# Turning z and writing it to memory at the end of the node update, with other filling products

**Profile.** The page is one execution under the profiler, slowest core; times in us unless marked ns, Lnnn a source line. Parts: engine busy times, 40 slices in busy tenths (PEclk is TensorE's granted clock), DMA queues, the critical chain, the costliest instruction groups (busy, mean ns, idle before and its releaser), DMA issues. The chain is left out here.

```text
span 1071.1 us, 45089 instructions
## 1 busy us (share of the span) xinstructions
PE 980.1 (92%) x14537; PEld 757.8 (71%) x14537; DVE 838.9 (78%) x3110; ACT 803.6 (75%) x1229; POOL 515.1 (48%) x672
## 2 busy tenths in 40 slices
PE   1377999999999999999999987899999999999996
PEld 1146777777777777777777775577777777777776
DVE  8796888888888888888888877656666666666657
ACT  2566888888888888888888854577777777777744
POOL 5347766676666666676664022522222222222227
PEclk9998999999999999999999999899999999999988
DMA  8162212222121211221221142499999999999932
GB/s 212 37 101 45 48 41 42 44 41 43 40 44 40 43 41 42 42 43 41 42 40 33 35 138 75 139 285 305 302 307 299 307 304 304 305 304 302 303 114 60
DMA packets 156539, 142.76 MB, mean 133 GB/s; under 512 B 36780, under 2 KB 148677, under 8 KB 156401
## 3 DMA queue, kind: packets, MB, share of 16 engines
q1 hardware_dynamic: 140605, 119.51, 36.1%
q0 software_dynamic: 12560, 21.10, 9.5%
q10 hardware_dynamic: 3336, 1.66, 0.7%
HBM read 134.45 MB, written 7.78 MB: 133 GB/s over the span
## 5 line engine op out<-in xcount | busy, mean ns | idle before, releaser
L758 POOL DMA_INDIRECT g_rows<-h_dram,g_src x360 | 348.2, 967 | 163.8 <-issue 110.5
L844 DVE TENSOR_SCALAR hot_key<-iota,w_keys 128x294 bf16<-128x294 f16 (+4 forms) x1600 | 412.5, 326 | 12.2 <-DVE w_keys L840 0.4
L909 PE MATMUL ps_counts<-hot_key,hot_src 128*128 128x294 bf16 (+3 forms) x2240 | 298.7, 272 | 12.2 <-issue 11.6
L971 ACT CAST counts<-ps_counts 128x784 f16<-128x784 f32 x320 | 261.3, 817 | 31.7 <-PE ps_counts L909 28.9
L960 ACT ACTIVATE hot_src<-ps_wsq 128x640 bf16<-128x640 f32 x320 | 226.1, 707 | 69.7 <-DVE w_keys L840 49.4
L884 PE MATMUL ps_sums<-h,counts 128*128 128x194 bf16 x1960 | 254.1, 247 | 0.6 <-ACT parts L948 0.6
L1138 ACT ACTIVATE sums<-ps_square,low_bias 128x1024 f16<-128x1024 f32 x202 | 225.4, 1116 | 17.7 <-PE ps_square L1084 13.1
L909 PEld LDWEIGHTS ps_counts<-hot_key,hot_src 128*128 128x128 bf16 x2240 | 191.7, 98 | 60.2 <-issue 22.6
L1231 POOL TENSOR_TENSOR sums<-sums,zsrc 128x128 f32<-128x128 f32 x202 | 82.2, 407 | 273.9 <-DVE zsrc L1176 273.9
L884 PEld LDWEIGHTS ps_sums<-h,counts 128*128 128x128 f16 x1960 | 165.7, 97 | 39.7 <-ACT counts L971 0.8
L1092 PEld LDWEIGHTS ps_z<-zpart,sums 128*128 128x128 f16 x4848 | 139.1, 96 | 44.8 <-issue 38.1
(11 more groups left out here) (231 smaller groups left out, 806.9 us busy)
## 6 DMA issues: line engine op xcount, KB each, us to landing
et<-in_edge_attr_2x_dram SPq DMA_DIRECT2D x202, 512.0 KB, 4.7
square<-lows_dram SPq DMA_DIRECT2D x404, 5.0 KB
g_rows<-h_dram,g_src POOLq DMA_INDIRECT x360
w_rows<-rows_dram SPq DMA_DIRECT2D x320, 10.0 KB
h_dram<-h POOLq DMA_DIRECT2D x7, 339.5 KB, 8.5
lows_dram<-lows SPq DMA_DIRECT2D x5, 402.8 KB
rows_dram<-rows SPq DMA_DIRECT2D x4, 402.8 KB
out_dram<-tmp SPq DMA_DIRECT2D x3, 512.0 KB
```

The source lines that it names most:

```text
L758: pool.indirect_dma_start(g_rows[:, q % 2, c, :], None, m["h3_dram"], bass.IndirectOffsetOnAxis(g_src[:, q, c:c + 1].bitcast(U32), 0)).the ...
L844: last = nc.vector.tensor_scalar(hot_key[:, i % OS, AT[j]:AT[j + 1]], iota[:, lo * T:hi * T], float(i % KM * KS), keys[:, i % 2, j:j + 1], ...
L909: last = nc.tensor.matmul(ps_counts[i % BS][:, b, (lo - b * WB) * T:(hi - b * WB) * T], hot_src[:, i % OS, j, :], hot_key[:, i % OS, at:at ...
L971: nc.scalar.copy(counts[:, half, :, i * WD:(i + 1) * WD].rearrange("p c (b d) -> p c b d", b=2), ps_counts[i % BS][:, :, 0:WB * T].rearran ...
```

**Timings so far.**

- median of 3 runs (lowest, highest): 1071.12 us (1070.15, 1072.52)
- the profiled execution, its own time: 1073.24 us
- its span in the profile: 1071.1 us
- TensorE (PE) busy, 700 to 1040 us: 335.26 of 340 us
- DMA share, 700 to 1040 us: 0.91
- first instruction of GpSimd (POOL) behind the branch: 663.96 us
- first load of SyncE (SP) behind the branch: 664.58 us
- granted TensorE clock, 661 to 665 us: 1.00
- 666 to 672 us: 0.50
- 673 to 675 us: 1.00
- 679 us on: 1.00

**Task.**

```python
h = jnp.maximum(_layernorm(x, axis=-1), 0.0)
x = x + _L0_gnn_ref(h, src, dst, W, b)      # mean of h[src] by dst, concat, @ W + b
h = jnp.maximum(_layernorm(x, axis=-1), 0.0)
zmax = jnp.max(h, axis=-1, keepdims=True)
q = GAMMA * zmax[src] * e[:, 1, :] + e[:, 0, :]
sum_q, sum_ac = segment_sum(q, dst), segment_sum(e[:, 1, :], dst)
z_new = BETA * h + (1.0 - BETA) * sum_q / (sum_ac + 1e-06)
x = x + where(deg > 0, z_new, h)
```

**Modification.** The turn of z, its copy out of PSUM and its write to memory move from the last stage to the end of the node update, in front of the branch; the read back stays in the last stage. The 12 filling products that stood behind the turn of z are dropped, and the node update's last run of filling products has 30 in place of 24. In the node update the turn uses a PSUM bank that is free by then. The buffer and the three semaphores are allocated earlier.

```diff
@@ -102,7 +102,7 @@
 WHOLE = float(3 << 22)
 assert SL * ST == N and SL + 3 <= P and SL == 2 * LM + 1
 HG = 8
-IDLE_BEGIN, IDLE_GROUP, IDLE_END, IDLE_Z = 12, 2, 24, 12
+IDLE_BEGIN, IDLE_GROUP, IDLE_END = 12, 2, 30
 HQ = SB * SN // HG
 assert HQ * HG == SB * SN and HQ <= P and (SN - 1) * SE == (HQ * HG - SB) * SH and HG == 2 * SB and 2 * SB * SW == P
 assert (SN - 2) % ER == 0 and WN % KM == 0
@@ -157,6 +157,8 @@
         m["et"] = sb("et", [P, ER, SB, SJ, F2])
         m["edges_in"] = [sem(f"b_edges_in{k}") for k in range(ER)]
         m["edge"] = edge
+        m["z_turned"] = sb("z_turned", [T, P])
+        m["z_turns"], m["z_steps"], m["z_moved"] = (sem("b_" + k) for k in ("z_turns", "z_steps", "z_moved"))
         m["square"], m["z_tiles"], m["iota64"] = sb("square", [4 * RT, ER // 2, SQ], FP16), sb("z_tiles", [ST, P]), sb("iota64_i", [P, D], I32)
         update_nodes(nc, sem, m, True)
         irregular = nc.values_load(m["irregular"][0:1, 0:1], min_val=0, max_val=8 * P)
@@ -1006,7 +1008,6 @@
         zpart = sb("zpart", [P, 3, ST], BF16)
         zrest = sb("zrest", [P, 3, ST])
         zstep = sb("zstep", [P, 2, ST])
-        z_turned = sb("z_turned", [T, P])
         flat = m["sums"][:].rearrange("p t f -> p (t f)")
         hot_dst = flat[:, 0:EH * SK * 2 * SW].rearrange("p (b j a w) -> p b j a w", j=SK, a=2, w=SW)
         at_lo = EH * SK * 2 * SW
@@ -1020,7 +1021,7 @@
         ps_both = [ps(f"ps_both{i}") for i in range(2)]
         ps_acc, ps_turn = [k[:, 0:256] for k in ps_both], [k[:, 256:512] for k in ps_both]
         z_split, rel_masked = (sem("b_" + k) for k in ("z_split", "rel_masked"))
-        z_turns, z_steps, z_moved = (sem("b_" + k) for k in ("z_turns", "z_steps", "z_moved"))
+        z_turns, z_steps, z_moved = m["z_turns"], m["z_steps"], m["z_moved"]
         rest, h_scaled, placed = sem("b_rest"), sem("b_h_scaled"), sem("b_placed")
         part_out, part_turned = sem("b_part_out"), sem("b_part_turned")
         edges_in = m["edges_in"]
@@ -1067,10 +1068,6 @@
                 pe.sem_inc(q_made, 2)
                 pe.sem_inc(part_out, 2)
                 pe.sem_inc(acc_added, 2)
-                nc.tensor.transpose(ps_turn[0][0:T, 0:P], m["z"][:], m["ident"][:]).then_inc(z_turns, 1)
-                flat_h = m["h3"][:].rearrange("p t f -> p (t f)")
-                for _ in range(IDLE_Z):
-                    nc.tensor.matmul(ps_square[:, 0:512], flat_h[:, 0:P], flat_h[:, P:P + 512], start=True, stop=True)
                 pe.wait_ge(z_moved, 32)
                 nc.tensor.transpose(ps_turn[1][:, 0:ST], z_tiles[:], m["ident"][0:ST, 0:ST]).then_inc(z_turns, 1)
 
@@ -1127,8 +1124,6 @@
             def _(act):
                 act.sem_inc(z_spread, 2)
                 act.sem_inc(part_turned, 2)
-                act.wait_ge(z_steps, 1)
-                act.dma_start(m["z_flat_dram"].rearrange("(t p) -> t p", p=P), z_turned[:]).then_inc(z_moved, 16)
                 act.wait_ge(z_moved, 16)
                 act.dma_start(z_tiles[:, 0:SL], m["z_flat_dram"][0:N].rearrange("(t l) -> t l", l=SL)).then_inc(z_moved, 16)
 
@@ -1154,8 +1149,6 @@
             @block.vector
             def _(dve):
                 dve.sem_inc(z_ready, 2)
-                dve.wait_ge(z_turns, 1)
-                nc.vector.tensor_copy(z_turned[:], ps_turn[0][0:T, 0:P]).then_inc(z_steps, 1)
                 nc.vector.tensor_copy(iota[:], iota_i[:]).then_inc(z_steps, 1)
                 dve.wait_ge(z_turns, 2)
                 nc.vector.tensor_tensor(zrest[:, 0, :], ps_turn[1][:, 0:ST], m["far"][:], ALU.add).then_inc(z_steps, 1)
@@ -1388,7 +1381,10 @@
             nc.vector.tensor_tensor(m["z"][:], m["z"][:], rstd, ALU.mult).then_inc(hmax, 1)
             nc.vector.tensor_tensor(m["coef"][:], m["coef"][:], rstd, ALU.mult)
             dve.wait_ge(hmax, G + 1)
-            nc.vector.tensor_scalar(m["z"][:], m["z"][:], GAMMA, None, ALU.mult)
+            nc.vector.tensor_scalar(m["z"][:], m["z"][:], GAMMA, None, ALU.mult).then_inc(hmax, 1)
+            if judge:
+                dve.wait_ge(m["z_turns"], 1)
+                nc.vector.tensor_copy(m["z_turned"][:], psT[0][0:T, 0, :]).then_inc(m["z_steps"], 1)
 
         @block.tensor
         def _(pe):
@@ -1424,6 +1420,8 @@
                 pe.wait_ge(deg_summed, 2)
                 pe.wait_ge(ones_set, 1)
                 nc.tensor.matmul(ps_judge[:], ones[:], counted[:], start=True, stop=True).then_inc(deg_total, 1)
+                pe.wait_ge(hmax, G + 2)
+                nc.tensor.transpose(psT[0][0:T, 0, :], m["z"][:], m["ident"][:]).then_inc(m["z_turns"], 1)
 
         @block.scalar
         def _(act):
@@ -1450,6 +1448,9 @@
             square(G - 1)
             act.wait_ge(ssq, G)
             nc.scalar.activation(total, total_sq, ACT.Sqrt, bias=m["eps"][:], scale=1.0 / D).then_inc(root, 1)
+            if judge:
+                act.wait_ge(m["z_steps"], 1)
+                act.dma_start(m["z_flat_dram"].rearrange("(t p) -> t p", p=P), m["z_turned"][:]).then_inc(m["z_moved"], 16)
 
         @block.gpsimd
         def _(pool):
```

**After the run.** New time over old: 0.998, so close to no change.

The changed kernel takes 1068.72 us (median of 18 runs, 1066.58 to 1071.33) against 1070.66 us for the kernel before (18 runs, 1068.93 to 1074.25): 1.94 us less. The ratio is 0.998 with a 95% interval of 0.9972 to 0.9988, so between 1.3 and 3.0 us faster. The profiled execution took 1067.33 us, its span is 1065.2 us.

The account below looks back on a forecast made before the run. The prediction took a serial stretch of 4.99 us behind TensorE's arrival, before blocks keeping TensorE 99% busy, as what counts. Gain 0.4 to 2.9 us, less some 0.5 for the clock: about 1.2 us faster, 1069.9 us, range 1067.6 to 1072.3.

Parts of the forecast that it names:

- the outcome held most likely: Whole kernel: a time within 0.2% of the kernel before, chance 0.58.
- The shift ahead of the branch: End of the node update: six more filling products, turn, copy and issue make all engines leave about 2.1 us later.
- TensorE's arrival near 669.8: Last stage, behind the branch: TensorE arrives near 669.8 us, against its first operation at 667.72 before.
- The turn of the tiles between 669.8 and 672.3: Last stage: the tiles are turned in this span instead of at 672.71, a gain of 0.4 to 2.9 us.
- my upper figure: Last stage: the longer time allowed for the read of the tiles, 2.65 us, from a span of 2.1 to 2.65.
- The low clock: First squares and spreading products of the last stage: without fillers they run at 1.2 GHz, costing some 0.5 us.
- The way to the slower side: Last stage: ScalarE as late as TensorE, first blocks longer at low clock, 1073.4 us; slower by over 0.2%, chance 0.12.

**Why the prediction was right, and which of its terms were off.**

The prediction was 1069.9 us, 1.2 us faster, within 1067.6 to 1072.3; measured are 1068.72 us and 1.94 us faster (1.3 to 3.0). Direction and range held, and so did the outcome held most likely, within 0.2%, if barely (0.18%); the gain was undersized.

**The cause.** Behind the branch TensorE arrives 3.7 to 4.3 us later than GpSimd: GpSimd's first instruction was at 663.96 us and TensorE's at 667.69 before, and in the changed kernel a product that waits for nothing, put there as a probe, started 4.27 us behind GpSimd's. The others are there soon: in the changed kernel ScalarE 0.05 us behind GpSimd, VectorE 0.53, SyncE 0.62. In the kernel before, turn, copy, write, read and the turn of the tiles ran behind TensorE's arrival, 4.99 us. In the changed kernel turn, copy and write are done ahead of the branch, the read runs while TensorE is on its way (its last packets are over by 668.3), and the tiles are turned as soon as it arrives (669.87). The stretch loses 4.99 us, all engines leave the update 2.2 us later, and 2.8 us remain at the turn of the tiles, 2.4 us at VectorE's addition for the eighth block of edges, 1.94 us in the medians.

**It takes both parts of the change.** Dropping the 12 filling products from the kernel before changed nothing that the times show (ratio 0.9997, 0.9985 to 1.0010). Moving the turn and the write but keeping the 12 products behind the branch made it 2.6 us slower than before (ratio 1.0024, 1.0009 to 1.0039), with the tiles turned 2.70 us later. Before, the products ran beside the transfers and held the turn of the tiles by only about 1 us; with the transfers done early they would stand in its way for 5.

**The shift ahead of the branch: right.** I had 0.9 us for the six extra products, which delay the judging product (its result decides the branch), and 2.1 us in all. z was ready 0.93 us later and GpSimd's first instruction came 2.19 us later, counted from the last reduction of z. With 24 instead of 30 products at the update's end the 0.93 is gone and the blocks start 0.7 us earlier. For the issue of the write I had 0.53 us; with the write put back behind the branch GpSimd came 0.57 earlier.

**TensorE's arrival near 669.8, 2.1 us later than before: right, with some luck.** The tiles' weight load began at 669.84. The list of waits puts that wait down to the read, but the read's last packets were over by 668.3 and the probe shows that TensorE itself was late. I had TensorE as far behind the others as before; in these two traces it was, 3.73 us behind GpSimd, but in the three others that show it the distance was 4.05, 4.24 and 4.27 us. Half a microsecond of the forecast hung on that.

**The turn of the tiles between 669.8 and 672.3: the term that was off.** I left open that ScalarE arrives as late as TensorE and took the middle of the bound, a gain of about 1.65 us at the turn, less 0.5 for the clock. ScalarE issued the read at 666.16, 0.05 us behind GpSimd's first instruction, and even 2.65 us for the read, my upper figure, end well ahead of TensorE. So nothing pushed the turn beyond TensorE's arrival, it came at the early end of my bound, 2.84 us earlier than before, and 2.4 were left at the eighth addition. That upper figure was read wrongly, too: the 2.65 us from the read to the turn before held about 1 us in which the filling products stood in the way. Without them the stretch of 4.99 us took 3.93 and the read 1.72 us from issue to use. And the late end by these terms is 669.8 + 2.65 = 672.45, not 672.3.

**The low clock: right in size.** I had 0.5 us for what the filling products behind the branch no longer give. From the turn of the tiles to the eighth addition it took 22.63 us before and 23.07 after, 0.44 us more; the other kernels without products behind the branch took 23.00 to 23.19, the changed kernel with the 12 put back 22.59. The clock in the changed kernel was 1.2 GHz from about 667.4 to 677.6 us; TensorE had been idle from 664.15 on, until 669.84.

**The way to the slower side** (ScalarE as late as TensorE, 1073.4 us) is excluded by the issue of the read at 666.16. Even with the write itself put back behind the branch, issued 0.06 us behind GpSimd's first instruction, the tiles were turned no later (8.52 us after the last reduction of z, against 8.69), though there the read's last packet came only 0.3 to 0.4 us before the turn, so the read, and not TensorE, ended last. The price of this way, 2.3 us slower, didn't follow from my terms either: the late end of the bound has ScalarE as late as TensorE and the 2.1 us in it, and still gave a gain of 0.4 us at the turn, so the low clock would have had to cost 2.7 us; it cost 0.44.

**What stays open** is why TensorE arrives last, and why by 3.7 us in one trace and 4.3 in another: the probe had no wait ahead of it that the profile shows, and no run shows what TensorE does meanwhile. The Trainium skill, "Runtime: NRT & Kernel Launch", section "Instruction fetch mechanics", says that a taken branch to code outside the two loaded pages forces a fetch by DMA before execution goes on. In the trace of before, the view of DMA from 664.5 to 666.0 shows such packets of instructions right behind the branch:

```profile
q8 instruction: 1, 0.02, 3.9%
q14 instruction: 2, 0.02, 3.3%
```

That agrees as far as it goes, but no run here shows whose packets they are, and they end well ahead of TensorE's first operation at 667.69.

**What to carry to other kernels.**

Behind a branch, find out for each engine when it really arrives, before pricing what runs there: what the late engine must do counts in full, what the early ones do may be free. Filling products that ran beside a transfer must be looked at again once the transfer is gone; here they would have turned a gain of 2 us into a loss of 2.6. And a wait that the profile puts down to a DMA is only that if the DMA's last packets are near its end: with TensorE waiting for the read they were 0.3 to 0.4 us before it, with TensorE itself late 1.5 us or more.

**What else the runs showed.**

The two profiled spans differ by 5.9 us (1071.1 and 1065.2), far more than the change is worth; the profiled execution of the kernel before was 2.6 us above its median and that of the changed one 1.4 below. About 2.9 us of it lie in the kernel's last 34 us, which the change doesn't touch: from VectorE's last addition (1036.99 and 1033.96) to the end it took 34.1 us before and 31.2 after. There TensorE stands idle between the last block and the final turns, and the clock with which it begins them differs. The windows at its start, of the kernel before and of the changed one (length, busy of PE, PEld, DVE, ACT and POOL with their instructions, granted clock, DMA share, GB/s):

```profile
1037.57:1039.57 2.00, 2.00 (x9) 2.00 (x10) 0.00 (x0) 0.00 (x0) 0.06 (x1) 0.50 0.03 8
1039.57:1045.57 6.00, 6.00 (x36) 6.00 (x35) 3.33 (x4) 2.29 (x9) 2.69 (x6) 0.61 0.00 0
```

```profile
1034.54:1036.54 2.00, 2.00 (x18) 2.00 (x19) 0.26 (x1) 0.54 (x2) 0.06 (x1) 1.00 0.03 8
1036.54:1042.54 6.00, 6.00 (x56) 6.00 (x55) 6.00 (x8) 3.75 (x14) 4.76 (x11) 1.00 0.00 0
```

At 1.2 GHz TensorE makes 9 products in the first 2 us, at 2.4 GHz 18. With the write behind the branch the trace had the low clock here as well, with 24 products at the update's end the full one, so it doesn't follow the place of z's turn. I take it for a part of the 5 us over which the runs of one kernel spread, which isn't shown; reading the stretch around the change from one fixed instruction is what made differences of half a microsecond visible.

The small transfers don't take one fixed time. Where both stood behind the branch, the write of 24.5 KB took 1.44, 1.57 and 2.39 us from its issue to the issue of the read, and the read of 24.4 KB, where TensorE was waiting for it, 1.71 and 1.72 us to its use; in the changed kernel the read's last packets came about 2.0 us after its issue. The Trainium skill, "DMA: Bandwidth & Descriptors", section "Anatomy of one DMA — SWDGE (gpsimd) path", gives about 2.0 us of fixed cost for a transfer on GpSimd's path; these ran on ScalarE's queue, and came out on both sides of it.
